# A two-layer vision tower on one core: the first layer's attention in three batches of image groups, interleaved with its norms

**Profiler page.** The page is one execution under the profiler, slowest core; times in us unless marked ns, Lnnn a source line. Parts: engine busy times, 40 slices in busy tenths (PEclk is TensorE's granted clock), DMA queues, the critical chain, the costliest instruction groups (busy, mean ns, idle before and its releaser), DMA issues.

```text
span 653.0 us, 10176 instructions
## 1 busy us (share of the span) xinstructions
PE 556.3 (85%) x3648; PEld 534.1 (82%) x3648; DVE 365.1 (56%) x882; ACT 248.5 (38%) x509; POOL 237.0 (36%) x182
## 2 busy tenths in 40 slices
PE   5787578998999999999993478299799778999997
PEld 5676578998899999999993467298789668999997
DVE  0636574865555465455551665966875653445553
ACT  0323433133445354364431134354544323343431
POOL 1400400176447657566443622645753300011300
PEclk9978766999999999999997597678768667999999
DMA  9900000086266575575621230000020100000001
GB/s 349 361 1 1 1 1 1 7 308 205 99 220 255 177 262 214 191 272 180 213 62 54 79 132 1 1 1 2 0 68 2 66 1 1 1 2 1 1 1 56
DMA packets 23623, 62.79 MB, mean 96 GB/s; under 512 B 6336, under 2 KB 16480, under 8 KB 20896
## 3 DMA queue, kind: packets, MB, share of 16 engines
q1 hardware_dynamic: 17504, 55.59, 23.6%
q0 software_dynamic: 1728, 3.54, 1.7%
q10 hardware_dynamic: 4352, 3.15, 1.5%
HBM read 53.32 MB, written 8.95 MB: 95 GB/s over the span
## 4 chain that ended last, share of the span: by engine, by line
PE 74%; DVE 17%; ACT 3%; issue 3%; DMA 2%; POOL 1%; SPq 0%; DVEq 0%; ACTq 0%
PE bank L594 21%; PE bank L611 12%; PE bank L402 10%; PE bank L418 6%; PE bank L941 4%; PE bank L955 3%; PE bank L746 2%; PE bank L913 2%; PE bank L815 2%; DVE Y L1391 2%; PE bank L767 2%; PE bank L929 2%; PE bank L734 1%; DVE qkw L1744 1%; PE bank L978 1%
## 5 line engine op out<-in xcount | busy, mean ns | idle before, releaser
L653 POOL TENSOR_TENSOR w0l<-stage,w0h 128x768 fp32r<-128x768 f32 x32 | 58.5, 1830 | 119.1 <-ACT w0h L637 113.0
L611 PE MATMUL bank<-w0d,a0h 128*128 128x192 f32 x492 | 83.0, 326 | 1.0 <-DVE H L713 1.0
L611 PEld LDWEIGHTS bank<-w0d,a0h 128*128 128x128 f32 x492 | 79.7, 190 | 1.3 <-DVE H L713 1.3
L692 DVE TENSOR_SCALAR a0t<-bank 128x256 f32<-128x256 f32 (+1 forms) x114 | 50.8, 446 | 44.3 <-PE bank L594 44.1
L664 ACT ACTIVATE bank<-bank 128x256 f32<-128x256 f32 x96 | 35.3, 368 | 92.6 <-PE bank L594 88.0
L651 POOL TENSOR_TENSOR w0t<-stage,w0t 64x768 fp32r<-64x768 f32 x32 | 58.3, 1822 | 4.6
L594 PE MATMUL bank<-XWh,w0h 128*128 128x256 f32 x192 | 55.8, 291 | 3.6 <-DVE XWl L1619 1.4
L594 PE MATMUL bank<-XWh,w0t 128*128 128x256 f32 x192 | 54.4, 283 | 0.0
L594 PE MATMUL bank<-XWl,w0t 128*128 128x256 f32 x192 | 54.4, 283 | 0.0
L594 PE MATMUL bank<-XWh,w0l 128*128 128x256 f32 x192 | 54.3, 283 | 0.0
L594 PE MATMUL bank<-XWl,w0h 128*128 128x256 f32 x192 | 54.3, 283 | 0.0
(11 more groups left out here) (257 smaller groups left out, 1451.4 us busy)
## 6 DMA issues: line engine op xcount, KB each, us to landing
stage<-moe0w SPq DMA_DIRECT2D x17, 1536.0 KB, 7.7
w0d<-moe0d SPq DMA_DIRECT2D x17, 576.0 KB, 4.0
stage<-moe1w SPq DMA_DIRECT2D x4, 1056.0 KB, 4.9
patch<-patches SPq DMA_DIRECT2D x4, 768.0 KB, 8.0
slots_in<-zero SPq DMA_DIRECT2D x4, 768.0 KB, 17.6
XR<-slots_in SPq DMA_DIRECT2D x16, 192.0 KB, 3.8
slots_out<-YO ACTq DMA_DIRECT2D x16, 192.0 KB, 2.3
XR<-slots_in SPq DMA_DIRECT2D x16, 64.0 KB, 3.8
```

The lines of the kernel that those rows point to most:

```text
L611: last = nc.tensor.matmul(bank[e_bank(qpar, t, shared)][:, 0:D], A0["h"][qpar][:, fc, t * P:(t + 1) * P], W0[par]["down"][:, fc, :], start ...
L653: ins = engine.tensor_tensor(W0[par]["l"][:, mat, :], src, W0[par]["h"][:, mat, :].bitcast(F32), ALU.subtract)
L692: nc.vector.tensor_scalar(A0["t"][fc % 2][:, 0:width], bank[2 + fc % 2][:, 0:width], LIMIT, -LIMIT, ALU.min, ALU.max).then_inc(S0["clip_re ...
```

**Old kernel.**

| what | us |
|---|---|
| median of 3 runs | 652.83 |
| lowest, highest | 652.76, 656.52 |
| the profiled execution, its own time | 654.62 |
| its span, first to last instruction | 653.0 |
| TensorE busy (weight loads) | 556.3 (534.1) |
| VectorE, ScalarE, GpSimd busy | 365.1, 248.5, 237.0 |
| mean granted clock of TensorE | 0.879 |

**Task.**

```python
h = patches @ tokW + b                                  # 1152 x 192
x = layernorm(h); q, k, v = x @ Wq, x @ Wk, x @ Wv      # layer 0
h = h + softmax(q @ k.T / sqrt(192)) @ v                # within each image of 36 tokens
x = layernorm(h)
h = h + shared(x) + sum over the 2 best of 8 experts    # 192 -> 768 -> 192, silu(gate) * up
# layer 1: a gated linear attention with 12 heads, then a shared expert and the 2 best of 3 (192 -> 384 -> 192)
```

**Change tried.** The attention is cut into its three batches on all engines, and the batches are interleaved with each other and with the two norms. In the lists of TensorE, ScalarE and VectorE the loops over all batches become functions of one batch (`project_qk`, `project_v`, `dots`, `turned`, `mixed`, `back`; `exponents`, `turned_out`, `mixed_out`; `shift`, `divide`, `attended`), called in an order written out by hand. Norm 0 has chunks of 4, 3 and 2 tiles. Projections use a ring of three banks, and ScalarE alone copies them out. Units 0 to 2 of the shared expert and the router, now in thirds, stand among norm 1's chunks. `bases` and `slots` stand together after unit 1 of chunk 1; `share` and `weights` move to the second expert's work (queue number 4). ScalarE's splits of the shared expert's weights are spread. The zeroing goes behind the shared expert's weights in SyncE's queue, and its source tile gets a place that the attention's tiles don't use. Cut to its core:

```diff
+LN_TILES = (((0, 4), (4, 7), (7, 9)),) + (((0, 3), (3, 6), (6, 9)),) * 3
+RING = (5, 6, 2)
+S_BANK, PT_BANK, PV_BANK = (3, 7, 0), (1, 1, 0), ((3, 4), (7, 1), (2, 6))
+BACK = ((0, 2, 3), (2, 3, 4), (3, 5, 7), (5, 6, 1), (6, 8, 6), (8, 9, 3))
...
+            def project_qk(b, j):
+                g0, g1 = BATCHES[b]
+                n = (g1 - g0) * GW
+                for i in range(4):
+                    a, dst = i * HALF, ring(j + i)
+                    for k, (x, w) in enumerate(terms(wa3, wcols2(a, a + HALF), slice(g0 * GW, g1 * GW))):
+                        last = nc.tensor.matmul(dst[0:HALF, 0:n], w, x, start=(k == 0), stop=(k == 4))
+                    last.then_inc(proj_done, 1)
...
+            for j in range(3):
+                embed(j, range(*PBLK[j]))
+            embed(3, (6,))
+            transposes(0, 0)
+            embed(3, (7,))
+            embed(4, (8,))
+            pe.wait_ge(ln_lo, 2)
+            project_qk(0, 0)
+            transposes(0, 1)
+            transposes(0, 2)
+            dots(0, 4)
+            project_v(0, 4)
+            pe.wait_ge(ln_lo, 4)
+            project_qk(1, 6)
+            pe.wait_ge(ln_lo, 6)
+            turned(0)
+            dots(1, 10)
+            mixed(0, 6)
+            project_qk(2, 10)
+            back(0)
+            dots(2, 14)
+            project_v(1, 14)
+            turned(1)
+            project_v(2, 16)
+            mixed(1, 16)
+            turned(2)
             transposes(1, 0)
+            mixed(2, 18)
+            back(1)
+            back(2)
+            pe.wait_ge(ln_lo, 8)
+            e_gate_up(pe, 0, 0, 0, 0, range(1))
+            pe.wait_ge(a0_add, 6)
+            e_gate_up(pe, 0, 0, 0, 0, range(1, 2))
+            router(3 * D, E0, range(0, 3), rt_z)
             transposes(1, 1)
-            pe.wait_ge(ln_lo, 8)
+            pe.wait_ge(ln_lo, 9)
             transposes(1, 2)
-            e_gate_up(pe, 0, 0, 0, 0, range(3))
+            pe.wait_ge(ln_lo, 10)
+            router(3 * D, E0, range(3, 6), rt_z)
+            e_gate_up(pe, 0, 0, 0, 0, range(2, 3))
             pe.wait_ge(ln_lo, 12)
-            router(3 * D, E0, rt_z)
+            router(3 * D, E0, range(6, 9), rt_z)
...
+            split_weights(0, WAh, WA2, NWA)
+            deviations(0, 0)
+            split_weights(1, L1h, L12, QKVG)
+            high(0, 0)
+            deviations(0, 1)
+            projected_qk(0, 0)
+            deviations(0, 2)
+            for i in range(1, 4):
+                projected_qk(0, i)
+            high(0, 1)
+            high(0, 2)
+            for i in range(2):
+                projected_v(0, i)
+            exponents(0)
             for i in range(4):
+                projected_qk(1, i)
+            turned_out(0)
+            e_split_act(act, 0, 0, 0, 32, None)
+            mixed_out(0)
+            exponents(1)
...
+            exponents(2)
+            turned_out(1)
+            deviations(1, 0)
+            for i in range(2):
+                projected_v(2, i)
+            e_split_act(act, 0, 0, 3, 32, None)
+            mixed_out(1)
+            turned_out(2)
+            high(1, 0)
+            mixed_out(2)
+            deviations(1, 1)
+            deviations(1, 2)
+            high(1, 1)
...
+            shift(0)
+            divide(0)
+            shift(1)
+            divide(1)
+            attended(0)
+            shift(2)
+            statistics(1, 0)
+            divide(2)
+            normal(1, 0)
+            low(1, 0)
+            attended(1)
+            statistics(1, 1)
+            attended(2)
+            normal(1, 1)
+            statistics(1, 2)
+            normal(1, 2)
+            low(1, 1)
...
-            e_dve(dve, 0, 0, CHW, None, None, None, {2: scores, 3: lambda: compare(u, E0), 4: choose})
-            e_dve(dve, 1, 1, CHW, None, None, lambda: e_acc(dve, 0),
-                  {2: bases, 3: slots, 4: experts})
-            e_dve(dve, 2, 0, CHW, 3, None, lambda: e_acc(dve, 1), {0: lambda: share(sc, E0, comb[:], True), 1: weights})
+            e_dve(dve, 0, 0, CHW, None, None, None,
+                  {1: lambda: low(1, 2), 2: scores, 3: lambda: compare(u, E0), 4: choose})
+            e_dve(dve, 1, 1, CHW, None, None, lambda: e_acc(dve, 0), {1: placed, 2: experts})
+            e_dve(dve, 2, 0, CHW, 3, None, lambda: e_acc(dve, 1))
...
-            e_dve(dve, 4, 0, WT, 9, (3, 1), lambda: e_copy(dve, 1, 1, None))
+            e_dve(dve, 4, 0, WT, 9, (3, 1), lambda: e_copy(dve, 1, 1, None),
+                  {1: lambda: share(sc, E0, comb[:], True), 3: weights})
```

More of the change, by code:

```diff
@@ L758, in _ @@
[L758 to L768, removed]
-                    for g in range(a, min(a + 2, GROUPS)):
[L770 to L773, removed]
@@ L775, in _ @@
-            pe.wait_ge(proj_out[0], 7)
-            pe.wait_ge(proj_out[1], 6)
-            for b, (g0, g1) in enumerate(BATCHES):
+                        last = nc.tensor.matmul(bank[j][:, (t - t0) * D:(t - t0 + 1) * D],
+                                                pb[:, k, (t - t0) * P:(t - t0 + 1) * P], tokw_sb[:, k, :],
+                                                start=(k == 0), stop=(k == PATCH_K - 1))
+                if tiles[-1] == t1 - 1:
+                    last.then_inc(tok_done, 1)
@@ new lines, in project_v @@
+            def project_v(b, j):
+                for i, a in enumerate(range(*BATCHES[b], 2)):
+                    dst = ring(j + i)
+                    for g in range(a, min(a + 2, GROUPS)):
+                        for k, (x, w) in enumerate(terms(wa3, wcols2(2 * D, 3 * D), slice(g * GW, (g + 1) * GW))):
+                            last = nc.tensor.matmul(dst[0:GW, (g - a) * D:(g - a + 1) * D], x, w, start=(k == 0),
+                                                    stop=(k == 4))
+                    last.then_inc(proj_done, 1)
@@ L800, in _, with back, router @@
                     last.then_inc(a0_o, 1)
[L801 to L805, removed]
-                        last = nc.tensor.transpose(
-                            bank[(6 + j) % 8][:, (t - t0) * D + half * HALF:(t - t0) * D + (half + 1) * HALF],
-                            oT[:, half, t * P:(t + 1) * P], ident[0:HALF, 0:HALF])
-                last.then_inc(a0_back, 1)
-            def router(col, width, z):
-                for t in range(TILES):
+            def back(b):
+                pe.wait_ge(a0_oc, 2 * b + 2)
+                for t0, t1, at in BACK[2 * b:2 * b + 2]:
+                    for t in range(t0, t1):
+                        for half in range(2):
+                            last = nc.tensor.transpose(
+                                bank[at][:, (t - t0) * D + half * HALF:(t - t0) * D + (half + 1) * HALF],
+                                oT[:, half, t * P:(t + 1) * P], ident[0:HALF, 0:HALF])
+                    last.then_inc(a0_back, 1)
+            def router(col, width, tiles, z):
+                for t in tiles:
                     for i, (x, w) in enumerate(terms(wa3, wcols2(col, col + width), slice(t * P, (t + 1) * P))):
@@ L1012, in router1 @@
                 pe.wait_ge(ln_lo, 24)
-                router(3 * D + E0, E1P, rt1_z)
+                router(3 * D + E0, E1P, range(TILES), rt1_z)
             pe.wait_ge(ln_lo, 22)
@@ L1501, in _, with divide @@
                                         ALU.subtract).then_inc(a0_shift, 1)
-            for b, (g0, g1) in enumerate(BATCHES):
+            def divide(b):
+                g0, g1 = BATCHES[b]
                 n = g1 - g0
@@ L1650, in mixture @@
                     own.settle()
-            norm(2, mixture, paced=True)
+            for c in range(CH):
+                mixture(c)
+                statistics(2, c)
+                normal(2, c)
+                low(2, c)
             def gw(ap):
```

250 lines of the change are left out of this document (119 added, 131 removed).

**Forecast.** Bound by latency: each stage waits for the whole one before, and the clock falls in the gaps. 28.0 - 5.7 (clock) - 3.0 (share and weights) = 19.3 us gained; 654.62 gives 635.3, median 633.5 us, range 624 to 644.

**Effect.** New time over old: 0.973, so faster.

| | kernel before | changed kernel |
|---|---|---|
| median, us | 656.55 (10 runs) | 639.17 (10 runs) |
| lowest to highest, us | 652.76 to 658.55 | 633.28 to 641.86 |
| profiled execution, us (span) | 654.62 (653.0) | 638.24 (636.6) |
| mean granted clock | 0.879 | 0.900 |

The ratio is 0.973, with a 95% interval of 0.969 to 0.977: faster, by 17.4 us between the medians.

A forecast was written before the change was run, and what follows sets the result against it.

The forecast's parts named there:

- The clock, 5.7 us: TensorE's clock falls twice, near 23 us and in the small matmuls and transposes from 66.2; 5.7 us off, ends 0 and 10.
- The fall near 23 us: Half clock after TensorE's wait in norm 0, slowing tiles 7 and 8 and what follows; booked at 3.0 us.
- The fall near 69: Half clock among the router's small matmuls and transposes, slowing unit 2 and the router's last third; booked at 2.7 us.
- The port at the first scaling, 24.5 us: Norm 0's first scaling contends with GpSimd's weight split; first transposes start at 22.7 at best, 26.3 at worst, taken at 24.5.
- The 28.0 us: Gain up to the unit behind the selection matmuls, 119.64 to 91.6, if TensorE kept 2.4 GHz and no port was contended.
- share and weights, net 3.0: In the second expert they wait for GpSimd's splits: 3.3 us booked, 0.35 leaves the third chunk; net 3.0 us lost.
- Edits at nothing: Scatter's indices 3.4 us earlier from bases and slots together, and the later zeroing, are worth nothing.
- The interval between third unit and first expert: From the unit behind the selection matmuls to the first expert's first unit: stays 38 to 39 us (39.2 before).
- rival B: Attention hand-offs cost 0.3 us more each (6 us), plus two more clock falls (4 us); 9.3 saved, 643.5 us; chance 0.17.
- A (no falls): Clock holds from 24 us on, its falls hidden in waits; 25.0 us saved, 627.8 us; chance 0.20.
- C (1.2 GHz all through the batches): TensorE stays at 1.2 GHz from 29.6 to 76 us; router ends at 110, some 8 us slower, 661 us; chance 0.05.
- D (no change): Gain given back behind the front, as the scatter's transfers or first experts' loads are late; 652 us; chance 0.05.

The follow-up runs named there:

- share back: share() and weights() moved back into the shared expert's third chunk, against the changed kernel; 634.96 us, ratio 0.965 to the kernel before.
- router wide: Router's 8 weight columns repeated 24 times, 192 columns per matmul, against the changed kernel; 635.23 us, ratio 0.967 to the kernel before.
- units after: Units 0 to 2 and the whole router put behind norm 1's last transposes, against the changed kernel; 643.99 us, ratio 0.978 to the kernel before.
- slots apart: bases, slots and experts put back behind units 2, 3 and 4 of the second chunk, against the changed kernel; 635.37 us, ratio 0.967.
- the repetition: The changed kernel measured again, unedited, as base of the follow-up comparison; 637.85 us, ratio 0.972 to the kernel before.
- the late split: Layer 1's weights split only after the high part of norm 0's first chunk, against the changed kernel; 634.76 us, ratio 0.968 to the kernel before.
- the combination: Changed kernel with share and weights moved back, layer 1's weights split later, router widened to 192 columns; 627.34 us, ratio 0.953 to the kernel before.
- zeroing first: Zeroing put back ahead of the shared expert's weights in SyncE's queue, against the changed kernel; 637.11 us, ratio 0.969 to the kernel before.
- narrow combination: Changed kernel with share and weights moved back and layer 1's weights split later, router left at 8 columns; 632.78 us, ratio 0.966 to the kernel before.

**Why the prediction was right, and where it was off.**

- **The direction and the mechanism.** The projections start at 30.6 us (forecast 29.6), turning back ends at 62.1 (62.2), the softmax is covered. The walk through the batches held to within 1.5 us at every handover up to 62 us. What carried it was to follow each engine's list with the durations of before, TensorE's own work setting the pace. One wait was another than named: the 0.7 us near 58 were to be for ScalarE's copy of the turned weights; it was 0.85 for VectorE's norm, and 0.16 for the copy.
- **The clock, 5.7 us: this is the step that missed, in its places more than in its size.** The fall near 23 us, booked at 3.0, did not happen in the profiled execution, with 3.18 us of idle time at that place; it did in four of the seven profiled executions that have that wait (share back, router wide, units after, slots apart), where norm 1's first transposes came 1.6 to 3.3 us later than in the repetition, and in none of the four where the late split shortens it to 0.5. The fall near 69 was booked at 2.7 and cost 5.2: the three tiles' transposes, the second third, unit 2 and the last third all ran at 1.2 GHz. A third fall, 92.9 to 99.6 us, was not foreseen; a unit (94.80 to 98.14) took 3.34 us for 1.76 and the selection matmuls 0.70 for 0.37, 1.9 us. Together 7.1 for 5.7. That the totals lie so near is partly luck: one fall that was booked did not come, and one that was not booked did. So the router ended at 80.7, inside the 76 to 84 named, and the unit behind the selection matmuls at 98.8, inside 91 to 99: 20.8 us gained for 22.3 booked.
- **The port at the first scaling, 24.5 us.** Measured 25.94, near the worst case named (26.3). The projections were then 1.0 us late, and the attention made that up against the durations I had used. Taking the lock away brought 2.7 us at the scaling and 2.4 at the second norm, so it was a full term of the sum, where I had only placed 1.8 us of it inside a start time (24.5 for 22.7). The 28.0 us, said to hold if no port was contended, thus already had a part of it in them.
- **share and weights, net 3.0.** 3.30 us of wait for 3.3 booked, and 2.8 net where they were moved back. The two ops that would each wait are the two that did.
- **Edits at nothing.** The indices earlier and the zeroing later are worth nothing that these runs can tell, as booked.
- **The interval between third unit and first expert** was to be 38 to 39 us; it was 39.4, against 39.2 before. The 0.35 us of wait that I took out of the third chunk did not come out of this stretch; why is not traced.
- **The sum.** Between the profiled executions 16.4 us were gained for 19.3: 1.5 is missing at the third unit, nearly all of it the clock term, and 1.4 behind it (4.4 lost there for 3.0, of which 0.8 comes after the second expert and is not traced). Between the medians it is 17.4; the remaining 3.7 of the 5.7 us in the absolute time are the reference point, as the three runs of before lay low in the spread of ten. In absolute time the 639.17 us are even nearer to rival B (643.5) than to the forecast (633.5); by gain they are nearer to the forecast (17.4, against 19.3 and 9.3).
- **Rivals.** A (no falls) is refuted by the clock rows, but the wide router shows what it would have been worth. C (1.2 GHz all through the batches) is refuted by the granted clock of 1.00 from 24 to 60 us; its own sum was 1.6 us short too (110 for 103.4 and 3.0 for the share make 9.6, not 8). It had its reason in the short transposes. By the Trainium skill, "TensorE: Matmul & The Clock Gate", "Part 4: PE-mode transpose", the full clock does not engage for these. The trace does not agree for mixed work: the eight of 25.94 took 1.06 us and ran inside a stretch at 1.00. They lie between other matmuls, and no run here has transposes alone. B's extra 0.3 us a hand-off is not seen; of its two more falls of the clock none came in the attention; one that nobody booked came near 93. D (no change) is refuted by the time.

**What to carry to other kernels.**

Before a stage is split, follow each engine's list by hand with measured durations; the walk was right to within 1.5 us over 35 us. The errors were in what the walk does not contain: the clock, and the port that VectorE and GpSimd share. So when small VectorE ops are moved, look first at what GpSimd does at their new place (3.3 and 2.7 us of waiting here, each avoided by moving a call to another place). And a busy TensorE is not always a fast one: here the clock fell around the router's matmuls of 8 columns and stayed low for the work behind them. Repeating the operand to 192 columns cost 0.08 us in fifteen matmuls and kept the clock to 80 us at least.

**What the runs showed of the hardware.**

- **The router's matmuls, narrow and wide.** Fifteen router matmuls of 8 columns took 1.57 us at 2.4 GHz, those of 192 columns 1.65 (63.88 to 65.53 us in the combination): 0.105 and 0.11 each. All seven profiled executions with the narrow router in this order of work (changed, again, share back, late split, slots apart, zeroing first, narrow combination) lost the clock at 69 or 74 us; the three with the wide one kept it through the router and to 80 us at least, with the same wait of 1.17 us at norm 1. With the narrow router the clock also fell in units after (83.4 us) and in the kernel before (99), each time among its matmuls. Why the width decides is not shown here.
- **The length of a fall varies** between executions of nearly the same order: 69 to 86 us in three (changed, again, zeroing first), 69 to 79 (late split) and 69 to 82 (narrow combination) in one each, 74 to 77 in two (share back, slots apart). The last two are the ones in which it had fallen near 26 us already. How much of the spread of 633 to 642 us in ten runs of one kernel this makes is open; no run set it on purpose.
